# Second attention's queries by pairs of heads in seven block products for eight, with P normalised on GpSimd

## The diff under test

The queries of two heads become one product of 2 x 2 blocks: the inner dimension in halves, by the two halves of the tokens, by the two heads. Seven block products of 6 matmuls (128 x 512) replace eight of the same size. The sums of blocks of x are made once, from pairs of token tiles (0 with 4, 1 with 5, ...) ahead of the first pair; those of the weights are made for each pair on GpSimd, with their high parts on ScalarE. The results leave PSUM by a copy (ScalarE) and seven additions for each pair (VectorE) instead of four copies on ScalarE. VectorE keeps the reciprocal of P's row sums, and the multiplication moves to GpSimd. Buffers move; the fills are no longer interleaved with the first queries. The core of the diff:

```diff
+        def q_terms(s, par):
+            x_op = (xb[:, 0], xb[:, 1], xs[:, 1], xs[:, 0], xb[:, 2], xs[:, 2], xs[:, 3])[s]
+            if s < 2:
+                w_op = wa[:, :, 2 * s * P:2 * (s + 1) * P]
+            elif s < 6:
+                w_op = ws[:, :, (1, 0, 3, 2)[s - 2], :]
+            else:
+                w_op = wl[:, par]
...
+        Q_DONE = {(0, 0): 1, (0, 1): 4, (1, 1): 5, (1, 0): 7}
...
+            def normalised(i, j, f):                                # on GpSimd
+                k = 4 * i + 2 * j + f
+                pool.wait_ge(p1_inv, 2 * k + 2)
+                pool.tensor_tensor(p1[:, f], p1[:, f], over(inv1[:, f], P), ALU.mult).then_inc(p1_norm, 1)
...
+            def pair_sums(i, s):                                    # on VectorE
+                dve.wait_ge(q1_mm, Q_STEPS * i + s + 1)
+                acc = bank[:, s % 2, :]
...
+                    dve.tensor_tensor(q_t1[:, 0, 0:HALF], acc, q_p[:, :], ALU.add).then_inc(q1_sum, 1)
...
+                elif s == 5:
...
+                    dve.tensor_tensor(q_t1[:, 1, HALF:TOK], acc, q_p[:, :], ALU.add).then_inc(q1_sum, 1)
+                    dve.tensor_tensor(q_r[:, :], acc, q_r[:, :], ALU.add).then_inc(q1_sum, 1)
+                else:
+                    dve.wait_ge(q1_sum, Q_STEPS * i + 6)
+                    dve.tensor_tensor(q_t1[:, 1, 0:HALF], acc, q_r[:, :], ALU.add).then_inc(q1_sum, 1)
...
             def pair(i, par):                                       # on VectorE
...
                         if f == 1:
                             ot1_lo(i, j, 0, par)
                             if more:
-                                normalised(i + j, 1 - j, 0)
+                                inverse(i + j, 1 - j, 0)
...
                         if not start:
                             for b in range(4 * j + 2 * f, 4 * j + 2 * f + 2):
                                 add_o(i - 1, b, 6 + b % 2)
+                        if f == 0 and not late:
+                            pair_sums(i + 1, 5 if j else 1)
                     if more:
-                        normalised(i + j, 1 - j, 1)
+                        inverse(i + j, 1 - j, 1)
                     ot1_lo(i, j, 1, par)
+                    if not late:
+                        for s in (6,) if j else (2, 3, 4):
+                            pair_sums(i + 1, s)
...
             def scores(i, j, f):                                    # on TensorE
-                pe.wait_ge(q1_out, 2 * n + f + 1)
+                pe.wait_ge(q1_sum, Q_STEPS * i + Q_DONE[j, f])
...
                     values(0)
-                    if not late:
-                        queries(i + 1, j, 0)
+                    for s in () if late else (5,) if j else (0, 1):
+                        queries(i + 1, 1 - par, s)
                     p_transposes(1)
                     outs(1)
...
                     values(1)
-                    if not late:
-                        queries(i + 1, j, 1)
+                    for s in () if late else (6,) if j else (2, 3, 4):
+                        queries(i + 1, 1 - par, s)
```

More of the change, by code:

```diff
@@ new lines, in two_layer_block @@
+        xnr = at("xnr", [P, 2, D], R + 96 * KB)
+        scr = at("scr", [P, NB, NE], R + 100 * KB)
+        rep1 = at("rep1", [P, NB, NE], R + 102 * KB)
+        rep2 = at("rep2", [P, NB, NE], R + 104 * KB)
+        w_r = at("w_r", [P, 2, D], R + 108 * KB, F32R)
+        xw2 = at("xw2", [P, 2, D], R + 108 * KB)
+        gate = at("gate", [P, NB, NE], 64 * KB)
+        lnw = at("lnw", [P, D], 66 * KB)
+        top1 = at("top1", [P, NB, 8], m + 8 * KB + 256)
+        top2 = at("top2", [P, NB, 8], m + 8 * KB + 512)
@@ new lines, in two_layer_block @@
+        xc = at("xc", [P, 2, 2 * P], R + 88 * KB)
+        q_p = at("q_p", [P, HALF], R + 88 * KB)
+        q_r = at("q_r", [P, HALF], R + 90 * KB)
+        o_t1 = at("o_t1", [P, 2, 2, 2, TOK], R + 40 * KB, F32R)
+        q_t1 = at("q_t1", [P, 2, TOK], R + 72 * KB)
+        k_t1 = at("k_t1", [P, 2, TOK], R + 80 * KB)
+        m1 = at("m1", [P, NB, P], R + 96 * KB)
+        p1 = at("p1", [P, 2, 4, P], R + 100 * KB)
+        p_t1 = at("p_t1", [P, 2, D], R + 104 * KB)
+        w_o1 = at("w_o1", [P, 2, 2, 2, D], R + 112 * KB, F32R)
@@ L192, in two_layer_block @@
+        v1 = at("v1", [P, 2, NB, P], 56 * KB)
+        sm1 = at("sm1", [P, 2, 4, P], 64 * KB)
         pk = at("pk", [P, 3, D], R, I32)
@@ L666, in _ @@
                 load(sp, f0_c, 0, i, f0_src(i))
-            sp.wait_ge(ln_tr, tiles_of(2, NB))
+            for k in range(4):
+                sp.wait_ge(fill_stored[k], 16 * (FILLS // 4))
             for h in range(2):
@@ L675, in pair @@
                     for chunks, t, k, what in l1_items(i, j):
-                        src = row(l1_q, n + 3) if what == "q" else row(l1_o, n)
+                        src = row(l1_o, n) if what == "o" else row(l1_q, 2 * i + (4 if what == "q0" else 5))
                         load(sp, chunks, t, k, src)
@@ L780, in _, with q_diffs @@
                 pool.tensor_tensor(rs2[:, 4 * f:4 * f + 4], ve2[:, 4 * f:4 * f + 4], minus_half[:, 0:4], ALU.pow).then_inc(ln2_rs, 1)
-            low(pool, f0_c, 0, F0_Q + 2, f0_dst(F0_Q + 2, 1), f0_dst(F0_Q + 2, 0))
+            def q_diffs(i):
+                (c0, t0, i0), (c1, t1, i1) = q_weights(i)
+                r0, r1 = raw[:, c0.slot(i0), :], raw[:, c1.slot(i1), :]
+                lo, hi = slice(0, 2 * P), slice(2 * P, 4 * P)
+                pool.wait_ge(raw_loaded[c1.slot(i1)], c1.loaded(t1, i1))
+                if not (isinstance(i, int) and i == 0):
+                    pool.wait_ge(ws_low, i)
+                pool.tensor_tensor(wd[:, 0, :], r1[:, lo], r1[:, hi], ALU.add).then_inc(ws_sum, 1)
+                pool.wait_ge(raw_loaded[c0.slot(i0)], c0.loaded(t0, i0))
+                pool.tensor_tensor(wd[:, 2, :], r0[:, lo], r1[:, lo], ALU.subtract).then_inc(ws_sum, 1)
+                pool.wait_ge(ws_sum, 4 * i + 1)
+                pool.tensor_tensor(wd[:, 1, :], wd[:, 0, :], r0[:, lo], ALU.subtract).then_inc(ws_sum, 1)
+                pool.wait_ge(ws_sum, 4 * i + 3)
+                pool.tensor_tensor(wd[:, 3, :], r0[:, hi], wd[:, 1, :], ALU.subtract).then_inc(ws_sum, 1)
@@ L783, in pair @@
+            pool.wait_ge(f0_mm, NB)
+            q_diffs(0)
+            q_lows(0, 0)
+            xs_lows(0)
+            q_diff_lows(0)
+            for p in range(1, 4):
+                xs_lows(p)
+            q_diffs(1)
+            q_lows(1, 1)
+            normalised(0, 0, 0)
+            normalised(0, 0, 1)
+            q_diff_lows(1)
             def pair(i, par):
+                late = isinstance(i, int) and i == H // 2 - 1
                 for j in range(2):
+                    more = not (late and j == 1)
+                    if more:
+                        normalised(i + j, 1 - j, 0)
@@ L785, in pair @@
                     for chunks, t, k, what in l1_items(i, j):
-                        if what == "q":
-                            low(pool, chunks, t, k, w_q1[:, 1 - j, 1, :], w_q1[:, 1 - j, 0, :])
-                        else:
-                            low(pool, chunks, t, k, w_o1[:, par, j, 1, :], w_o1[:, par, j, 0, :])
+                        if what == "q0":
+                            if more:
+                                normalised(i + j, 1 - j, 1)
+                            q_lows(i + 2, par)
@@ L790, in _ @@
+                        if what == "o":
+                            low(pool, chunks, t, k, w_o1[:, par, j, 1, :], w_o1[:, par, j, 0, :])
+                    if len(l1_items(i, j)) == 1:
+                        if more:
+                            normalised(i + j, 1 - j, 1)
+                        if len(l1_items(i, 1)) > 1:
+                            q_diffs(i + 2)
+                    else:
+                        q_diff_lows(i + 2)
             pairs(pool, pair)
@@ L1040, in _, with q_copy, q_highs, q_diff_highs @@
                 act.activation(z_t[:, b % 2, 0, :], bank[:, 4 + b % 2, :], ACT.Copy).then_inc(zt_high, 1)
-            def q_evac1(i, j, f):
-                n = 2 * i + j
-                act.wait_ge(q1_mm, 2 * n + f + 1)
+                if 2 <= b < 6:
+                    high0(F0_V + b - 2)
+            def q_copy(i):
+                act.wait_ge(q1_mm, Q_STEPS * i + 1)
                 if not (isinstance(i, int) and i == 0):
-                    act.wait_ge(s1_mm, 2 * n + f - 3)
-                act.activation(q_t1[:, j, f * HALF:(f + 1) * HALF], bank[:, f, :], ACT.Copy).then_inc(q1_out, 1)
+                    act.wait_ge(q1_sum, Q_STEPS * i - 2)
+                act.activation(q_p[:, :], bank[:, 0, :], ACT.Copy).then_inc(q1_copy, 1)
+            def q_highs(i, par):
+                (c0, t0, i0), (c1, t1, i1) = q_weights(i)
+                if not (isinstance(i, int) and i == 0):
+                    act.wait_ge(q1_mm, Q_STEPS * i - 5)
+                high(act, c0, t0, i0, wa[:, 0, :])
+                act.wait_ge(raw_loaded[c1.slot(i1)], c1.loaded(t1, i1))
```

(186 more changed lines are left out.)

236 lines of the change are left out of this document (112 added, 124 removed).

## The program it belongs to

```python
def _L1_xattn_ref(hidden_states, key_value_states, attention_mask, position_bias, ln_weight, w_q, w_k, w_v, w_out):
    x = _rmsnorm(hidden_states, ln_weight)
    h_q = (x @ w_q.T).reshape(b, lq, H, DH)              # H = 32, DH = 128, D = 512
    h_k = (key_value_states @ w_k.T).reshape(b, lk, H, DH)
    h_v = (key_value_states @ w_v.T).reshape(b, lk, H, DH)
    score = jnp.einsum('bqhd,bkhd->bhqk', h_q, h_k)
    score = score + position_bias[None]
    score = jnp.where(m, score, -jnp.inf)
    score = jax.nn.softmax(score, axis=-1)
    score = jnp.where(m, score, 0.0)
    attn = jnp.einsum('bhqk,bkhd->bqhd', score, h_v).reshape(b, lq, H * DH)
    return hidden_states + attn @ w_out.T
...
x = x + _L0_ffn_ref(_layernorm(x, axis=-1), ...)
x = x + _L1_xattn_ref(_layernorm(x, axis=-1), ctx_4096, mask_BxSxS2_bk0, ...)
```

## The kernel as it stood

| | before |
|---|---|
| median of 3 runs | 1724.51 us |
| the profiled execution's own time | 1722.65 us |
| its span in the profile | 1720.8 us |
| TensorE busy | 1672.7 us (97%) |
| VectorE busy | 1226.3 us (71%) |
| ScalarE busy | 736.0 us (43%) |
| GpSimd busy | 580.6 us (34%) |
| chain that ended last | PE 86%, DVE 7%, issue 3% |

### Its profile

One profiled execution on the slowest core, in us unless ns is written; L12 is line 12 of the kernel. 1 busy time (PEld: TensorE's weight loads), 2 busy tenths in 40 slices (PEclk: granted clock), 3 DMA queues, 4 the chain that ended last, 5 costly groups with the idle time before them and its releaser, 6 DMA issues.

```text
span 1720.8 us, 26939 instructions
## 1 busy us (share of the span) xinstructions
PE 1672.7 (97%) x8520; PEld 1402.3 (81%) x8520; DVE 1226.3 (71%) x2226; ACT 736.0 (43%) x1888; POOL 580.6 (34%) x443
## 2 busy tenths in 40 slices
PE   7999999999999999999999999999999999989998
PEld 5777888887888888888877787888888888868887
DVE  7779667668778778778783546666666666777775
ACT  4233222425445445445454356445454445542221
POOL 2445444444454454454452301111111111122221
PEclk9999999999999999999999999999999999999999
DMA  4455565533102102102022333233323332323231
GB/s 141 136 172 182 171 209 172 154 118 111 56 21 72 55 19 73 53 20 73 19 68 68 102 106 102 90 114 114 106 90 109 114 114 93 116 74 104 81 110 49
DMA packets 121896, 169.97 MB, mean 99 GB/s; under 512 B 9440, under 2 KB 62944, under 8 KB 121824
## 3 DMA queue, kind: packets, MB, share of 16 engines
q1 hardware_dynamic: 112480, 164.66, 29.5%
q10 hardware_dynamic: 9344, 4.40, 0.9%
HBM read 124.99 MB, written 44.04 MB: 98 GB/s over the span
## 4 chain that ended last, share of the span: by engine, by line
PE 86%; DVE 7%; issue 3%; POOL 1%; ACT 1%; DMA 1%; SPq 0%; DVEq 0%; ACTq 0%; POOLq 0%
PE bank L306 24%; PE bank L308 23%; PE bank L307 23%; PE bank L334 5%; PE bank L1977 3%; PE bank L1736 3%; PE bank L1923 3%; DVE w_o L298 1%; POOL wop L410 1%; DVE raw L1233 1%; DMA raw<-l_k_dram 1%; DVE k_raw L1322 1%; DVE q_t L1275 0%; DVE x L1376 0%; DVE st L340 0%
## 5 line engine op out<-in xcount | busy, mean ns | idle before, releaser
L306 PE MATMUL bank<-w_o,o_t 128*128 128x512 f32 x512 | 212.6, 415 | 1.4 <-DVE x L1376 1.4
L410 POOL TENSOR_TENSOR wop<-raw,wop 128x1024 fp32r<-128x1024 f32 x60 | 145.7, 2434 | 191.5 <-ACT wop L829 191.5
L308 PE MATMUL bank<-w_o,o_t 128*128 128x512 f32 x512 | 201.3, 393 | 0.0
L307 PE MATMUL bank<-w_o,o_t 128*128 128x512 f32 x512 | 199.8, 390 | 0.0
L298 POOL TENSOR_TENSOR w_q<-raw,w_q 128x512 fp32r<-128x512 f32 x32 | 41.3, 1292 | 406.3 <-ACT w_q L294 406.3
L1603 DVE TENSOR_TENSOR x<-bank,x 128x512 f32<-128x512 f32 x128 | 87.6, 690 | 65.5 <-PE bank L308 64.6
L739 POOL TENSOR_TENSOR q_sq<-q_raw 128x512 f32<-128x512 f32 x64 | 71.3, 1114 | 165.9 <-ACT q_raw L842 165.7
L829 ACT ACTIVATE wop<-raw 128x1024 fp32r<-128x1024 f32 x62 | 64.7, 1059 | 145.3 <-PE bank L308 137.7
L910 ACT ACTIVATE p_t<-bank 128x512 fp32r<-128x512 f32 x64 | 38.3, 599 | 201.3 <-PE bank L334 201.3
L306 PE MATMUL bank<-wop,cb 128*128 128x512 f32 x280 | 112.2, 401 | 12.6 <-DVE wop L1279 5.8
L1055 ACT ACTIVATE p<-sm,nmx 128x128 f32<-128x128 f32 x256 | 99.4, 393 | 51.9 <-DVE nmx L1588 51.9
(11 more groups left out here) (219 smaller groups left out, 4533.7 us busy)
## 6 DMA issues: line engine op xcount, KB each, us to landing
v_d<-stg SPq DMA_DIRECT2D x64, 256.0 KB, 2.6
k_d<-stg SPq DMA_DIRECT2D x64, 256.0 KB, 2.2
raw<-l_q_dram SPq DMA_DIRECT2D x64, 256.0 KB, 3.3
raw<-l_o_dram SPq DMA_DIRECT2D x64, 256.0 KB, 3.9
k_t<-k_d SPq DMA_DIRECT2D x32, 512.0 KB, 4.9
v<-v_d SPq DMA_DIRECT2D x32, 512.0 KB, 3.3
raw<-l_k_dram SPq DMA_DIRECT2D x19, 512.0 KB, 4.3
pk<-f_p_dram SPq DMA_DIRECT2D x33, 256.0 KB, 3.7
```

What stands on the lines that cost most here:

```text
L306: pe.matmul(dst, lh, rh, start=(first and k == 0), stop=False)
L307: pe.matmul(dst, lh, rl, start=False, stop=False)
L308: last = pe.matmul(dst, ll, rh, start=False, stop=(final and k == n - 1))
L410: eng.tensor_tensor(wop[:, g % RING, 1], raw_block(W_OPERAND[g % STEPS]), wop[:, g % RING, 0].bitcast(F32), ALU.subtract).then_inc(op_low, 1)
```

## Timing with the edit

Run time went up by 3.5%.

The kernel became slower: 1785.05 us (median of 4 runs, 1783.47 to 1786.16) against 1725.95 us before, a ratio of 1.0346 (95% interval 1.0325 to 1.0367), or 59 us. The profiled execution took 1786.16 us, with a span of 1784.4 us against 1720.8.

A forecast was written before the change was run, and what follows sets the result against it. It took TensorE as the bound in the second attention, busy 80.00 of 80.00 us. 1724.5 - 22.6 (product saved) + 40.5 (waits) + 5 (start) = 1747 us, 8 times in 10 between 1724 and 1768.

The forecast's parts named there:

- The step on the saving: On TensorE in the second attention: each pair of heads loses one product of six matmuls, 1.4 us; 22.6 us over 16 pairs.
- The step on the split: VectorE waits for product 5 (second head), one addition (first head), delaying the split; TensorE waits 1.1 and about 0.5 us.
- Its third wait: TensorE's scores directly behind the last product need its sum: the split and one addition, about 1.1 us more.
- So 2.7 us of waits stand against 1.4 us saved: Three TensorE waits behind VectorE's in-order work total 2.7 us in each of 15 rounds: 40.5 us added.
- the start at 5 us: Operands made on three engines and first seven products without fills between them add 5 us at the start.
- 40.5 less 22.6: Waits of 40.5 us over 15 rounds, less 22.6 us of TensorE products saved over 16 pairs.
- P's move: P's multiplication to GpSimd costs nothing: GpSimd is busy 12.64 of 80 us; VectorE's freed 0.69 us goes to additions.
- The way to the other side: VectorE early enough that only the last product's wait remains, 0.7 us a round (10.5 us), start free: about 1712 us.

## Review

### Why the prediction was wrong in size

The prediction was 1747 us with a range to 1768, slower by 22.5 us; measured were 1785.05 us, slower by 59 us. The direction and the kind of loss were right: waits behind VectorE's order outweigh the product that is gone. But one wait was missing from the list, and the other waits and the start were put too small.

**The main cause.** Seven block products (numbered 0 to 6) instead of eight do save their time on TensorE, but the new work on VectorE and GpSimd was placed so that in each round, the work on one pair of heads, TensorE came to four things before they were ready: the bank for the second values (P by V) in both heads, the sum of product 6 for the scores behind it, and the second output weight. That is 4.62 us in a round of 34.44 us, for 1.4 us saved. With order of work alone changed (the sums of products 1 and 5 behind the split of the attention output, product 6 ahead of the second P transposes, the second output weight ahead of the query weights and its high part ahead of the second exponentials) the change with all its arithmetic took 1709.73 us, and TensorE was busy 80.00 of 80.00 us in the rounds. The difference of 75 us between the two is the price of the order.

**The step on the saving held.** It said that a pair of heads loses six matmuls, 1.4 us, off the path. Once nothing waited, a round took 29.54 us against 31.10 before; the other 0.16 us is a loss before the outputs that the kernel before already had.

**The step on the split held in kind and fell short in size.** It said that VectorE, standing still for products 1 and 5 ahead of the scores' chain, would let TensorE wait 0.5 us in a pair's first head and 1.1 us in the second before the second values. Measured: 0.86 and 1.26 us. Its third wait, for the sum of the last product, was put at 1.1 us in the sum (and at 0.7 in the case for the other side) and was 1.14. The three came to 3.26 us for 2.7. The first two are the largest part: with only those additions moved behind the split the kernel took 1740.7 us, 44 us less.

**The step that failed: "So 2.7 us of waits stand against 1.4 us saved".** The list of waits was not complete. On GpSimd the second output weight's low part now stood behind 2.0 us of query lows (1280.81 to 1282.72), and TensorE lost 1.36 us in each round waiting for it. The trace of before had shown that there was no room: the low part ended at 1214.66 us and the outputs began at 1214.88, 0.16 us later than the transposes ahead of them allowed. With that weight ahead of the others in the order the change took 1767.34 us, 17.7 us less. The forecast net for the rounds, 40.5 less 22.6, was 18 us; 44.2 us were measured, and some 17 to 19 us of the difference are this wait (17.7 us came back with it; 14 rounds of 1.36 us are 19).

**The step that failed: the start at 5 us.** The prediction set this figure without working it out from rows; it was 19.3 us. In the first pair there are no outputs to fill the time in which VectorE stands behind product 1, so the wait for the split's bank is 4.79 us there, and the granted clock was 0.50 for the matmuls behind it. Up to 1.3 us of it, an estimate, comes from GpSimd: its operation on 1024 columns stretched VectorE's small operation behind the maximum to 1.51 us from 0.17, and the exponentials and the copy of product 0 on ScalarE waited for it. With the sums of products 1 and 5 behind the split, the first addition to x came 11.9 us earlier. What is left at the start with all orders mended is 10.0 us; that was not taken apart, and its cause stays open. Part of it may be VectorE's scaling of x by the norm's weights, which took 2.05 us beside GpSimd's 1024-column operations and 0.68 us alone, ahead of a wait of 3.70 us on TensorE that the mended kernel still has (3.7) and the kernel before has not; that link was only read from the trace.

**P's move.** The prediction said that it costs nothing. With the multiplication put back on VectorE the kernel took 1852.83 us: in the change's order another microsecond costs more on VectorE than on GpSimd. It was not quite free on GpSimd: there P's multiplication (1279.81 to 1280.85 us) held up the weights' low parts, whose first high part ScalarE had ready at 1280.31, so some 0.4 us of the 1.36 us for the output weight may be its share. That is an estimate, and no run tests it alone. With the order mended P is on GpSimd too, and TensorE waits for nothing in the rounds.

**The way to the other side.** The prediction put it at about 1712 us if only the wait behind the last product remained and the start cost nothing. VectorE did not come early enough. With the order mended the time was 1709.73 us, close to that number by chance: no wait remains in the rounds, and the start still costs 10 us.

### What to carry to other kernels

When a change takes work from the bounding engine and gives it to others, write down for every engine the order around the change, and for every thing that the bounding engine waits for, how long before its use it was ready in the trace before: the output weight here had no time to spare, so the first operation put ahead of it cost TensorE time. An instruction that waits for the bounding engine belongs behind the work that the bounding engine waits for. And shorten one wait at a time with the trace in hand, since work that was moved may have been covering another wait, as product 6 covered the output weight.

### What the runs showed of the hardware

VectorE's operations take longer beside GpSimd's, by kind: in the change the addition of the mask, with both inputs in SBUF, took from 691 to 1673 ns (median 693), and the small operation with a constant from 169 to 1539 ns (median 171), while the reduction stayed at 685 to 687 ns and the addition that reads PSUM at 678 to 693 ns. The Trainium skill, "SBUF — State Buffer", section "Who interferes with whom", says that VectorE's operations with two SBUF inputs contend with GpSimd's reads, that a `tensor_scalar` can where its operands meet the conditions of the two-port modes, and that a reduction on this chip never does. The trace agrees: the first two were stretched here and the reduction was not. In the rounds it cost nothing where TensorE did not wait on the chain: with GpSimd's long operations cut short the small operation fell from 634 to 170 ns in the mean and the kernel took 1786.01 us. It cost time where TensorE did wait: with P's multiplication on VectorE, one of the two in each head took 1.78 us for 0.69, ahead of a sum that TensorE needed.

After it stood still for 4.79 us TensorE's granted clock was 0.50, that is 1.2 GHz, and the query matmuls that followed started 0.43 us apart instead of 0.23 until 1058.70 us. The Trainium skill, "Perfetto Trace Analysis", section "Matmul Optimizations", advises matmuls back to back because the engine's power follows its use; these rows agree. A wait that long costs more than its own length.
